# A selective-scan kernel on eight cores: the ring of decay buffers holds two steps in place of three

**Trace summary.** How to read it: one execution, slowest core, us unless ns; L and a number is a source line. 1 busy time by engine, 2 the same in 40 slices (tenths; PEclk the granted TensorE clock), 3 DMA queues, 4 the chain that set the end, 5 groups by cost and what they waited for, 6 DMA issues and landing times. The chain is left out here.

```text
span 1583.9 us, 15804 instructions; the slowest of 8 cores (1573.1 to 1583.9 us)
## 1 busy us (share of the span) xinstructions
PE 1321.1 (83%) x4633; PEld 465.6 (29%) x4633; DVE 1231.0 (78%) x999; ACT 1162.5 (73%) x2070; POOL 1126.3 (71%) x460
## 2 busy tenths in 40 slices
PE   3689989888889888988889888888987899954986
PEld 1223322322233323322332223332323233311432
DVE  2078979887978888888988888879887999914474
ACT  3568886888687878787888868886889679513584
POOL 3058877787887978887878777878888788921352
PEclk9769989999999999999999999999999999966998
DMA  5433442434334434434343434343444254102000
GB/s 149 91 78 102 127 115 75 115 106 115 103 97 116 122 99 105 124 100 113 114 117 103 114 106 121 101 118 94 110 114 121 74 138 125 61 5 57 1 1 20
DMA packets 78928, 153.15 MB, mean 97 GB/s; under 512 B 17077, under 2 KB 18457, under 8 KB 78714
## 3 DMA queue, kind: packets, MB, share of 16 engines
q1 hardware_dynamic: 78842, 152.13, 35.8%
HBM read 97.03 MB, written 4.65 MB: 64 GB/s over the span
## 5 line engine op out<-in xcount | busy, mean ns | idle before, releaser
L1023 POOL TENSOR_TENSOR hs<-hs,c_all 128x1536 f32<-128x1536 f32 x256 | 882.1, 3448 | 247.8 <-DVE hs L937 238.0
L937 DVE TENSOR_TENSOR_SCAN hs<-decay,drive 128x1024 f32<-128x1024 f32 (+1 forms) x360 | 696.4, 1958 | 12.4 <-ACT decay L772 7.5
L772 ACT ACTIVATE decay<-dd,a_neg 128x504 f32<-128x504 f32 x688 | 439.8, 703 | 21.7 <-DVE hs L937 21.4
L930 DVE TENSOR_TENSOR drive<-dd,b_bank 128x1024 f32<-128x1024 f32 (+1 forms) x288 | 285.6, 1024 | 91.4 <-PE b_bank L520 90.6
L551 PE MATMUL y_a<-hs,fold 128*64 128x512 f32 x1024 | 297.3, 649 | 3.9 <-POOL hs L1023 3.6
L520 PE MATMUL b_bank<-proj,sel 32*128 32x512 f32 x368 | 211.1, 654 | 32.9 <-DVE drive L930 31.4
L734 ACT ACTIVATE drive_rows<-du_rows,b_rows 128x192 f32<-128x192 f32 x576 | 213.6, 443 | 8.0 <-PE drive L526 7.5
L594 PE MATMUL work<-pad,w_tap 97*128 97x512 f32 x270 | 143.5, 664 | 2.9 <-POOL pad L1047 2.9
L937 DVE TENSOR_TENSOR_SCAN hs<-decay,b_bank 128x512 f32<-128x512 f32 x72 | 87.1, 1210 | 67.0 <-ACT decay L772 51.2
L551 PE MATMUL y_b<-hs,fold 128*64 128x512 f32 x512 | 134.7, 605 | 0.0
L526 PE MATMUL b_bank<-ident,drive_rows 128*128 128x128 f32 x288 | 50.5, 302 | 78.6 <-ACT drive_rows L734 76.3
(11 more groups left out here) (197 smaller groups left out, 1408.2 us busy)
## 6 DMA issues: line engine op xcount, KB each, us to landing
c_all<-crow_scratch SPq DMA_DIRECT2D x512, 128.0 KB, 3.0
dd<-stage SPq DMA_DIRECT2D x192, 256.0 KB, 4.7
b_all<-crow_scratch SPq DMA_DIRECT2D x160, 128.0 KB, 3.2
crow_scratch<-proj SPq DMA_DIRECT2D x8, 256.0 KB, 3.1
image<-in_x SPq DMA_DIRECT2D x4, 384.0 KB, 7.0
act_scratch<-hs SPq DMA_DIRECT2D x1, 1536.0 KB, 8.1
hact<-act_scratch SPq DMA_DIRECT2D x8, 192.0 KB, 2.6
hprep<-act_scratch SPq DMA_DIRECT2D x7, 192.0 KB, 4.1
```

The lines of the kernel that those rows point to most:

```text
L772: i = act.activation(dst[:, 0 if t == TILES - 1 and s in POOLED else t, :, lo:hi], src[:, t, :, lo:hi], ACT.Exp, scale=a_neg[:, k, t, n:n ...
L930: dve.tensor_tensor(drive[:, tiles, :], dd[:, place_no(c, k) % PLACES, tiles, 1, :], b_bank[:, :].rearrange("p (o t) -> p o t", o=1).broad ...
L937: dve.tensor_tensor_scan(dst, dec, drv, 0.0, ALU.mult, ALU.add).then_inc(done, 1)
L1023: pool.tensor_tensor(r, r, c_all[:, at(c, NS, s) % CRING, :].rearrange("p (o t) -> p o t", o=1).broadcast_to([128, TILES, T]), ALU.mult).t ...
```

**Starting point.**

- time, median of 3 executions: 1585.68 us (1585.43 to 1586.52)
- profiled execution: time / span of the slowest core: 1585.69 us / 1583.9 us
- spans of the 8 cores: 1573.1 to 1583.9 us
- granted TensorE clock of the cores: 0.921 to 0.927 of full speed
- busy: PE / DVE / ACT / POOL: 1321.1 / 1231.0 / 1162.5 / 1126.3 us (83 / 78 / 73 / 71% of the span)
- decays written by ScalarE, first and last start: 84.7 and 1376.4 us

**Computes.**

```python
xc = x_act.reshape(Bb, Cc, hn, CS, wn, CS).transpose(0, 2, 4, 1, 3, 5)   # CS = 8: windows of 8 x 8 positions
...
# xs: 4 directions (k) x 192 channels x 64 positions of a window; delta = softplus(...), A = -exp(A_logs), N = 16 states
def step(h, inp):
    u_l, d_l, B_l, C_l = inp
    dA = jnp.exp(d_l[..., None] * A)                       # the "decay"
    h = h * dA + (d_l * u_l)[..., None] * B_l[:, :, None, :]   # the "drive"
    y = jnp.einsum('bkdn,bkn->bkd', h, C_l)
    return (h, y)
...
y = (y0 + y1 + y2 + y3)   # then layer norm, gate silu(z), projection
```

**Patch.** The constant `RING`, the number of ring slots of the decays, goes from 3 to 2. The slot of a step is its running number modulo `RING`; the decays of step s then wait for the scans of step s-2 instead of s-3. Slots get their zero edges written anew when the direction of the scan turns, once for each slot: in 2 steps in place of 3, at steps 0 and 16. The buffer takes 128x3072 float32 in place of 128x4608, and so does its clearing by GpSimd at the start.

```diff
@@ -41,7 +41,7 @@
 
 STEPS = [(k, n) for k in range(K) for n in range(NPAIRS)]
 NS = len(STEPS)
-RING = 3
+RING = 2
 CRING = 4
 STATES = 5
 PLACES = 3
```

**Effect.** About level: a run takes 0.29% less time than it did.

| | before | after |
|---|---|---|
| time, median | 1585.78 us (8 executions) | 1581.37 us (8 executions) |
| ratio, 95% interval | | 0.9971 (0.9961 to 0.9981) |
| profiled execution, time / span of the slowest core | 1585.69 / 1583.9 us | 1581.16 / 1578.9 us |
| ScalarE instructions of the writes of edges (L760) | 45 | 30 |

What follows compares the result with a forecast made beforehand. In the scan, VectorE and ScalarE were taken to limit by turns. Later decays, 8 x 0.4 = +3 us, less 2 us for removed edge writes, gave near +1 us: 1586.5 us, range 1581 to 1597.

Steps and rivals of the forecast that it cites:

- delayed decays: Scan: decays now beginning before step s-2's scans end start later; 0 to 1 us a chunk reaches the path, +3 us.
- 15 edge writes left out: Scan, ScalarE: 15 of 45 edge writes go, 15 x 0.238 = 3.6 us, perhaps half on the path: less 2 us.
- the decays of steps 14 and 1: Delayed decays would end at 651.6 and near 749.8 us, before ScalarE's next table loads at 651.93 and 750.61.
- 8 to 12 were forecast: Scan: about 8 to 12 us of new ScalarE waits a chunk, falling into its idle time.
- The case of 1602 us: In most chunks delayed decays push the SiLU or softplus burst and the acted step by 2 us: 1585.7 + 16.

**Why the prediction was wrong.**

It forecast 1586.5 us, a rise of 1 us: 3 us for delayed decays that reach the path, less 2 us for 15 edge writes left out. Measured were 1581.37 us, ratio 0.9971 (0.9961 to 0.9981), a fall of 4.4 us. Two terms of the sum failed: the delayed decays cost nothing, and the edge writes gave more than they last, by a way that the sum did not have. (A chunk is one of eight parts of the scan, with 32 steps; the decays are what ScalarE makes for each step's scans, into a ring of slots; an edge write puts the zeros into a slot at which the scan restarts in each window.)

**The main cause.** The kernel is faster because the write of a slot's zero edge at step 18 of each chunk is gone, and with it a pair of long chunks on every core. That write put 0.1 us on the path; this was enough for a stretch at the lower of TensorE's clock levels (1.2 in place of 2.4 GHz) to come where VectorE and ScalarE wait for TensorE. With two slots and only that write put back, the ratio to the kernel before is 0.9999 (0.9971 to 1.0028), and every core again has the long chunks (164.7 and 166.1 us in place of 163.8), which the kernel after the change has on no core from the fourth chunk on. With three slots and the third slot's writes left out, the ratio is 0.9971 (0.9957 to 0.9986), that of the change.

**That the delayed decays would cost little: right in the waits, too high in the sum.** The prediction followed the decays of steps 14 and 1 and found 0.3 and 0.8 us left before ScalarE's next table load; after the change 0.30 and 0.86 us are left. ScalarE's waits for a free slot rose from 22.7 to 117.3 us in the run, 11.8 us a chunk where 8 to 12 were forecast, and moved no scan: with two slots and with three, at equal edge writes, the scans of chunks 1 to 7 start within 0.03 us of each other. With two slots and the edges written in three steps the ratio is 1.0007 (0.9988 to 1.0025). The 3 us allowed for it were 0. Without them the forecast would have been 1583.7 us, the right way. The case of 1602 us, a delayed burst in most chunks, did not come.

**That the edge writes would give 2 us: the step that failed.** It took half of their busy time, 15 x 0.238 us, as if ScalarE's time summed up over the run. The whole change measured 4.4 us, and not for that reason. At step 18 of a chunk the Exp behind the write starts 0.12 us after it, so the scans behind it come 0.1 us later, under 1 us in eight chunks. The Trainium skill, page "ScalarE: Activation LUTs", section "What ACT_TABLE_LOAD costs", has back-to-back activations overlap by about 93 ns and one with immediate operands take 186 ns + 0.833 ns an element; for 24 elements that is an estimate of 206 ns and of 113 ns start to start. The trace agrees on the second (120 ns) and has 238 ns for the first. At step 2 the same write stands ahead of a wait for TensorE and is free: with it put back there alone, the ratio is 0.996 (0.9946 to 0.9975). And with all of the remaining 30 writes taken out too, nothing more is gained (0.9974, 0.9955 to 0.9992), where half of their busy time would have been another 3.6 us.

**What the sum had no term for: two chunks longer than the others.** On the slowest core the trace of before had chunks of 164.0, 164.8, 166.1 and 163.9 us with equal work, the 166.1 at a granted clock of 0.95 against 0.96. It could be seen before the change by cutting the span at the first scan of each chunk; the prediction looked at one chunk and multiplied by eight. On that core the pair costs 3.1 us against the chunks of after. Every other core has such a pair too, so none escapes: from the fourth chunk to the last scan the cores took 802.6 to 803.9 us before and 800.3 to 800.6 after.

**The 0.1 us calls the pair at once, on most cores.** A run with that write at step 18 of one single chunk took 1584.08 us (ratio 0.9987, 0.9976 to 0.9997). On five cores this chunk and the next took 164.7 and 165.9 us, on three 163.9 and 163.7, with the same 0.1 us of delay on all eight. Between one core of each kind, TensorE did the same up to step 25 (1.2 us busy in 3 us); then the granted clock fell to 0.57 in the mean of 4 us on one and stayed full on the other. On the first a pair of matmuls took 1.86 us in place of 1.06, a table load and the decays behind it came later, and the scan of step 26 started 0.8 us late. The slowest core of the kernel before shows the same in the first chunk of its pair: the clock falls 126.2 us behind the chunk's first scan, and not at 139.9 us as in the chunks of after.

**How the 4.4 us divide.** Between the slowest cores of the two profiles the spans differ by 5.0 us: 3.1 us in the pair, 0.8 us in the six other chunks together (0.4 and 0.2 in the first two, 0.2 in the one behind the pair, the others equal), 0.6 us before the first scan and 0.5 us in the token layers. The last two were tried by no run; they are of the size by which cores of one execution differ there.

**What stays open.** Why a shift of 0.1 us decides between the two places of the low stretch, and why three of eight cores took it without a pair, was not tried apart; that the low stretch causes the delay is read from the lengthened matmuls and the waits behind them. No run held TensorE busier through step 25 to keep the clock up.

**What to carry to other kernels.**

Where equal chunks repeat, cut the span chunk by chunk on every core and set the length beside the granted clock before making a sum: chunks that are longer at equal work tell of time that a sum made from one chunk does not hold. A small instruction is worth its start-to-start time only if the wait behind it is on the path, and a small shift can bring or spare a low stretch of TensorE's clock worth thirty times as much (0.1 us against 3 us here). A smaller ring is free where the producer's next job waits for another engine anyway; look at that wait's length, not at the new wait that appears.

**What was not expected of the hardware.**

Low stretches of TensorE's clock come at the same places in every chunk once the chunks take 163.8 us: 6.8, 44.3, 98.9 and 139.9 us behind the first scan, within 0.1 us, in chunks 4 to 6 of the slowest core after the change, and at the same places with no edge writes at all, 30 instructions fewer on ScalarE. Cores of one execution, with the same program, differ in the first chunk by 4 us (159.9 us at a clock of 0.91 on core 3 against 164.1 at 0.88 on core 6, after the change), by another 3.2 and 2.2 us in the next two, and so in their spans: 1567.4 and 1578.9 us. From the fourth chunk to the last scan these two cores differ by 0.3 us. The Trainium skill, page "TensorE: Matmul & The Clock Gate", section "What's actually happening", has the monitor that sets the clock run freely rather than start with the kernel, so that the place of the change varies from run to run; the different first chunks agree with that.
